# A two-layer decoder on one core: the order of weight folds, of expert address reads and of the second router

### Which function is being tuned?

```
# layer 1, cross attention (16 heads; ctx 4 x 512 x 64)
q_big = rope(einsum('bshk,hkq->bshq', x @ Wq.T, w_kc_q))      # 192 per head
kv_r  = rope(kv_c)                                            # 64
q_r, k_r = q_big @ W_qr[h], kv_r @ W_kr[h]                    # 64 each
attn  = softmax(q_r @ k_r.T)
out   = (attn @ kv_r) @ w_kc_kv[h] -> all heads @ Wo.T
# layer 1, experts (1024 tokens, 32 large experts of 96, 16 small of 128)
logits = x @ gate_w.T; sel = top_k(sigmoid(logits), 4)
w      = softmax(logits)[sel], normed to sum 1
large  = sum over the 4 of w * ((silu(x Wg[e]) * (x Wu[e])) Wd[e])
small  = the same with expert e // 2 of cWg, cWu, cWd
out    = large + 0.05 * small
```

### What does the change do?

Four edits, none of which adds or removes arithmetic. (1) Folds: the first four rotary folds stay in front; then come three query folds, rotary fold 4, three query folds, and so on, with four query folds behind rotary fold 7. VectorE copies in the same order. The wait for "x1q" stands ahead of the first query fold. (2) SyncE reads the two row addresses of step 0 after the tables are ready and ahead of the wait for the scatters. (3) TensorE makes the logits of part 1 ahead of the transpose of tile 6; ScalarE does the copies of 4 and 5, the scores of part 1, the copies of 6 and 7, the scores of part 2. (4) TensorE reads the large address of n+1 ahead of the down products of n-1 and the small one behind them.

```diff
+        def queries_folded(j):
+            return range(0) if j < 3 else range(3 * j - 9, H if j == NPAIR - 1 else 3 * j - 6)
...
+            sp.wait_ge(e_tabs, 1)
+
+            def row_address(i, h):
+                return sp.value_load(where[0:1, 2, 2 * i + h:2 * i + h + 1], min_val=0, max_val=DUMMY * P)
+
+            first = [row_address(0, h) for h in range(2)]
             sp.wait_ge(s_scat, 16 * NT * K1)
-            sp.wait_ge(e_tabs, 1)
...
-                    row = sp.value_load(where[0:1, 2, 2 * i + h:2 * i + h + 1], min_val=0, max_val=DUMMY * P)
+                    row = row_address(i, h) if i else first[h]
...
-                for g in range(NPAIR // 2):
-                    for v in range(2):
...
-                pe.wait_ge(ld["x1q"], 32)
-                for h in range(H):
...
+                for j in range(NPAIR):
+                    rotary(j // 2, j % 2)
+                    if j == 3:
+                        pe.wait_ge(ld["x1q"], 32)
+                    for h in queries_folded(j):
+                        query(h)
...
-                addresses(0)
+                large_address(0)
+                small_address(0)
...
                     if n + 1 < STEPS:
-                        addresses(n + 1)
+                        large_address(n + 1)
                     if n >= 1:
                         down(n - 1)
+                    if n + 1 < STEPS:
+                        small_address(n + 1)
...
+            logits_layer1(1)
             normed_turned(4, 6)
-            logits_layer1(1)
             normed_turned(4, 7)
             logits_layer1(2)
...
-                for g in range(NPAIR // 2):
-                    for v in range(2):
-                        copy(f, W2[:, v, 2 * g:2 * g + 2, :, :].rearrange("p g c d -> p (g c d)"), ps[6 + f % 2][:, 0:6 * DK])
+                for j in range(NPAIR):
+                    g, v = j // 2, j % 2
+                    copy(f, W2[:, v, 2 * g:2 * g + 2, :, :].rearrange("p g c d -> p (g c d)"), ps[6 + f % 2][:, 0:6 * DK])
+                    f += 1
+                    for h in queries_folded(j):
+                        copy(f, AQ[:, :, h * DQ:(h + 1) * DQ], ps[6 + f % 2][:, 0:2 * DQ].rearrange("p (c q) -> p c q", c=DC))
                         f += 1
...
-            for t in range(4, NT):
-                normed_turned(4, t)
+            for r in (1, 2):
+                for t in range(*HALVES[r]):
+                    normed_turned(4, t)
+                route_scores(r)
             experts_layer1()
```

More of the change, by code:

```diff
@@ L973, in fold_layer1, with rotary, query @@
                 pe.wait_ge(ld["x1fold"], 32)
-                for g in range(NPAIR // 2):
-                    for v in range(2):
[L976 to L987, removed]
-                pe.wait_ge(ld["x1q"], 32)
-                for h in range(H):
+                def rotary(g, v):
+                    dst, r = bank(), slice(64 * v, 64 * v + 64)
+                    for p in range(2):
+                        h = 2 * (2 * g + p)
+                        o = 3 * DK * p
+                        for c, hd, q0 in ((0, h, 0), (2, h + 1, 64)):
+                            pe.matmul(dst[:, o + c * DK:o + (c + 1) * DK], wqr_1[r, hd, q0:q0 + P],
+                                      wkr_1[r, hd, :], start=True, stop=True)
+                        for vv in range(2):
+                            rr, q0 = slice(64 * vv, 64 * vv + 64), 0 if v else P
+                            mm = pe.matmul(dst[rr, o + DK:o + 2 * DK], wqr_1[rr, h + v, q0:q0 + 64],
+                                           wkr_1[rr, h + v, :], start=True, stop=True)
+                    mm.then_inc(fold_mm, 1)
+                def query(h):
                     dst = bank()
@@ L1070, in rows_turned, with large_address, small_address @@
                     mm.then_inc(e_xt, 1)
-                def addresses(i):
+                def large_address(i):
                     at_large[i] = pe.value_load(where[0:1, 0, 2 * i:2 * i + 1], min_val=72 * 256, max_val=200 * 256 - 640)
+                def small_address(i):
                     at_small[i] = pe.value_load(where[0:1, 1, 2 * i:2 * i + 1], min_val=72 * 256, max_val=200 * 256 - 768)
@@ L1497, in fold_layer1 @@
                     f += 1
-                for g in range(NPAIR // 2):
-                    for v in range(2):
-                        copy(f, W2[:, v, 2 * g:2 * g + 2, :, :].rearrange("p g c d -> p (g c d)"), ps[6 + f % 2][:, 0:6 * DK])
+                for j in range(NPAIR):
[4 more added lines that the diff above has]
+                        copy(f, AQ[:, :, h * DQ:(h + 1) * DQ], ps[6 + f % 2][:, 0:2 * DQ].rearrange("p (c q) -> p c q", c=DC))
                         f += 1
-                for h in range(H):
-                    copy(f, AQ[:, :, h * DQ:(h + 1) * DQ], ps[6 + f % 2][:, 0:2 * DQ].rearrange("p (c q) -> p c q", c=DC))
-                    f += 1
             def rotated_queries(half):
@@ L1892, in experts_layer1 @@
             def experts_layer1():
-                route_scores(1)
-                route_scores(2)
                 def rows_turned(i):
```

### What did one profiled run look like?

One profiled execution on the slowest core, in us unless ns is written; L12 is line 12 of the kernel. 1 busy time (PEld: TensorE's weight loads), 2 busy tenths in 40 slices (PEclk: granted clock), 3 DMA queues, 4 the chain that ended last, 5 costly groups with the idle time before them and its releaser, 6 DMA issues.

```text
span 1337.4 us, 22874 instructions
## 1 busy us (share of the span) xinstructions
PE 1182.9 (88%) x7444; PEld 752.8 (56%) x7450; DVE 870.8 (65%) x2154; ACT 609.1 (46%) x1522; POOL 426.0 (32%) x569
## 2 busy tenths in 40 slices
PE   7687999899977887989999998999989992799995
PEld 3554665566753436646768435666336771466654
DVE  1587887765269898467763787665876744355553
ACT  1246777688263110247730016660237732466650
POOL 2152775454200000335540003440054424122232
PEclk9989999999987998989996999999989996899998
DMA  8054999000000100210002000000043035232215
GB/s 312 8 198 136 318 324 303 17 1 1 1 32 0 47 1 1 79 64 2 2 33 102 1 0 0 1 1 1 0 157 131 1 126 216 73 96 87 83 56 169
DMA packets 61170, 106.49 MB, mean 80 GB/s; under 512 B 5312, under 2 KB 49856, under 8 KB 57792
## 3 DMA queue, kind: packets, MB, share of 16 engines
q1 hardware_dynamic: 55040, 92.19, 20.3%
q0 software_dynamic: 3840, 10.75, 2.2%
q10 hardware_dynamic: 2176, 2.10, 0.5%
HBM read 57.44 MB, written 47.59 MB: 79 GB/s over the span
## 4 chain that ended last, share of the span: by engine, by line
PE 68%; DVE 19%; POOL 5%; issue 4%; DMA 2%; ACT 2%; SPq 0%; ACTq 0%; POOLq 0%; DVEq 0%
PE ps L751 9%; PE ps L740 7%; PE ps L1032 5%; PE ps L760 4%; PE ps L732 4%; PE ps L733 3%; PE ps L1089 3%; PE ps L1084 3%; POOL mem L1987 2%; PE ps L700 2%; PE ps L863 2%; PE ps L1107 2%; PE ps L1011 2%; PE ps L935 2%; DVE mem L1255 1%
## 5 line engine op out<-in xcount | busy, mean ns | idle before, releaser
L1987 POOL TENSOR_SCALAR mem<-mem 128x512 f32<-128x512 f32 x256 | 177.6, 698 | 310.0 <-DVE mem L1260 306.7
L1255 DVE TENSOR_REDUCE mem<-ps 128x1 f32<-128x512 f32 x256 | 175.3, 687 | 107.8 <-PE ps L733 99.5
L1786 ACT ACTIVATE mem<-ps,mem 128x512 f32<-128x512 f32 x256 | 177.0, 695 | 12.6 <-DVE mem L1255 8.9
L740 PE MATMUL ps<-mem 128*128 128x128 f32 x1024 | 159.8, 279 | 13.4 <-POOL mem L1987 12.6
L1779 ACT ACTIVATE mem<-ps 128x512 f32<-128x512 f32 x192 | 115.9, 605 | 92.0 <-PE ps L740 91.6
L740 PEld LDWEIGHTS ps<-mem 128*128 128x128 f32 x1024 | 118.8, 141 | 68.6 <-POOL mem L1987 49.6
L732 PE MATMUL ps<-rounded_at 128*128 128x512 f32 x256 | 124.5, 486 | 11.8 <-DVE rounded_at L1244 7.7
L751 PE MATMUL ps<-mem 128*64 128x256 f32 x1024 | 124.9, 386 | 2.4 <-ACT mem L1779 2.4
L1754 ACT ACTIVATE rounded_at<-ps 64x512 fp32r<-64x512 f32 x64 | 37.8, 591 | 180.3 <-PE ps L1013 169.2
L733 PE MATMUL ps<-rounded_at 128*128 128x512 f32 x256 | 102.5, 401 | 0.0
L1962 POOL TENSOR_SCALAR mem<-mem 128x1 f32<-128x1 f32 x48 | 9.5, 198 | 263.1 <-DVE mem L1195 248.9
(11 more groups left out here) (280 smaller groups left out, 2618.1 us busy)
## 6 DMA issues: line engine op xcount, KB each, us to landing
slots<-mem SPq DMA_DIRECT2D x15, 2312.0 KB, 9.8
mem<-in_f_w_dram SPq DMA_DIRECT2D x16, 1024.0 KB, 10.5
mem<-slots SPq DMA_DIRECT2D x96, 68.0 KB, 2.1
mem<-in_f_w_dram SPq DMA_DIRECT2D x24, 256.0 KB, 3.1
mem<-in_x_wq_dram SPq DMA_DIRECT2D x2, 2048.0 KB, 13.3
mem<-in_x_wo_dram SPq DMA_DIRECT2D x2, 2048.0 KB, 8.5
mem<-parts SPq DMA_DIRECT2D x8, 256.0 KB, 7.0
mem<-parts ACTq DMA_DIRECT2D x8, 256.0 KB, 7.6
```

Of the source, the lines that this page charges most:

```text
L740: mm = pe.transpose(ps[3 + j % 2][:, k * P:(k + 1) * P], PR[j % 6][:, k * P:(k + 1) * P], ident)
L1255: dve.tensor_reduce(nmax[:, i % 8:i % 8 + 1], ps[SB[lay][i % len(SB[lay])]][:, :], AX.X, ALU.max, negate=True)\
L1786: act.activation(PR[i % 6], ps[SB[lay][i % len(SB[lay])]][:, :], ACT.Exp, bias=nmax[:, i % 8:i % 8 + 1], accum_out=esum[:, i % 8:i % 8 + 1 ...
L1987: pool.tensor_scalar(PR[i % 6], PR[i % 6], rinv[:, i % 8:i % 8 + 1], 1.0, ALU.mult, ALU.mult)\
```

### What were the times without the change?

| | |
|---|---|
| median of 3 runs | 1339.19 us (1338.99 to 1341.48) |
| the profiled execution | 1339.69 us, of which span 1337.4 us |
| mean granted TensorE clock | 0.945 |
| busy: PE, DVE, ACT, POOL | 1182.9, 870.8, 609.1, 426.0 us |
| chain that ended last: PE, DVE, POOL, issue, DMA, ACT | 68, 19, 5, 4, 2, 2% |

### What happened to the run time?

Faster: a run takes 1.0% less time than it did.

The changed kernel takes 1325.03 us (median of 4 executions, 1323.97 to 1326.16), the kernel before on the same chip 1339.79 (4 executions, 1338.99 to 1341.48): ratio 0.9895, 95% interval 0.9882 to 0.9909. The profiled execution took 1324.37 us around a span of 1322.1, at a mean granted clock of 0.948. The forecast was 1325.2. The total is right to 0.2 us; its terms are not all right, and what they miss partly cancels. In the kernel before and in several others single executions come out 6 to 9 us above their median, and one of E9's 21 us above; only that one is left out of a ratio.

A forecast was written before the change was run, and what follows sets the result against it. Four limits were seen: low clock in folds, scatters then address reads, the router's waits, TensorE's alternating expert steps. 1339.69 - 6.7 - 1.35 - 0.35 - 6.0 + 0.4 - 0.5 for the median gave 1325.2 us; range 1321 to 1333.

The forecast's parts named there:

- Loads split: Experts' loop: one address load moved behind the down products makes 23 long steps short, 0.29 us each, 6.7 us less.
- The cover: Experts' loop: 0.6 us of time behind the down products hides the moved load; 0.4 by the skill's issue rate.
- second rival: Experts' loop: ScalarE or VectorE sets the step at 3.28 us, the 6.7 is gone, 1331.9 us; 0.12 with another rival.
- fourth rival: Experts' loop: the pause is a wait for turned activations, the split does nothing, 1331.9 us; 0.12 with another rival.
- Row addresses: SyncE before the second experts: two address reads leave the chain behind the last scatter, 1.35 us less.
- Router: Router of tiles 4 and 5: sigmoid 0.5 us earlier, 0.15 given back waiting for ranks, 0.35 us less.
- The bound of the prediction: Router: nothing gained if the copies cost the whole 0.5 us, about 0.5 lost if ranks come late, 0.5 at best.
- Folds: Second cross attention: alternated folds bring the high clock back during or right behind the first three query folds, 6.0 us less.
- first rival: Folds: the clock stays low through all the alternated folds, 6.0 us more instead of less, 1337.2 us; chance 0.10.
- two ends: Folds: clock back at the first query group, 6.0 us less, or never before the last four query folds, 6 more.
- allowance downstream: Experts' start: 0.4 us added because a late clock rise there could cost up to 1.5 us of gate products.
- third rival: Experts' loop: the moved load isn't hidden, 0.55 us more in each of 47 steps, 1357 us; chance 0.03.

The follow-up runs named there:

- E9: Changed kernel with the first three query folds already behind rotary fold 2 and one query fold left for the end: 1325.08 us, profiled execution 1331.25.
- E1: Kernel before with only the split of the address loads around the down products: 1332.67 us, ratio 0.9946.
- E7: Changed kernel with both address loads of the next step behind the down products: 1326.75 us, one execution.
- E6: Changed kernel with the small address read three times behind the down products instead of once: 1369.22 us, one execution.
- E10: Changed kernel with one more address load a step on ScalarE's sequencer, read and not used: 1333.15 us, one execution.
- E4: Kernel before with only the two first row addresses read ahead of the wait for the scatters: 1337.64 us, ratio 0.999.
- E3: Kernel before with only the router's new order on TensorE and ScalarE: 1340.25 us, ratio 1.0003.
- E5: Changed kernel with TensorE's ranks of tiles 4 and 5 ahead of the last logits instead of behind them: 1324.27 us, one execution.
- E2: Kernel before with only the alternated rotary and query folds: 1334.72 us, ratio 0.9959.
- E8: Changed kernel with the four output folds between the first rotary folds instead of ahead of them: 1324.83 us, ratio 0.988.
- E12: Changed kernel with ranks ahead of the last logits and an output fold in front of each of the first four rotary folds: 1322.33 us, ratio 0.9865.

### Why was the prediction right, step by step?

**Loads split (-6.7 forecast, -7.4 measured).** Right in mechanism and nearly in size. Before, two reads of 0.7 us stood between the issue of the gate products and that of the down products, and every second step the engine ran dry. E1 has the whole of it, E7 shows that only the order against the down products counts, E6 that the cover is real and small. Why only every second step of before ran dry, with the same two reads in each, no run asks. The size was low because the working took 0.29 from one step: a pair of steps took 6.55 us by the earlier trace rows and takes 2 x 3.12 = 6.24, so 0.31 a pair, 7.1 us in 23 pairs, and three of the long steps of before took 3.5. The mean fell from 3.258 to 3.101: 47 x 0.157 = 7.4.

**The cover.** Put at 0.6 us, measured at 0.35 to 0.44 (E6). What was missed is the hand-over from the read to the engine (0.16 in E6). The Trainium skill, "TensorE: Matmul & The Clock Gate" (Part 1), has the sequencer at about 62 ns for each MATMUL when it decodes in software, which would be 0.5 us for eight down products; the prediction's cover by that rule, 0.4, came near for another reason. The sequencer rows have 0.2 to 0.3 us from the down products' register work (1187.1) to the next read (1187.3), with eight products and eight weight loads issued between. The rule doesn't describe this kernel's stream. The same page's other case, products that go straight to the engine, fits it better, though no run here switches between the two.

**ScalarE or VectorE next (second rival, 0.12 with the fourth).** Gone: with steps of 3.12 the silu waited 3 times, and E10 shows some 0.4 us of room on ScalarE. "ScalarE had no slack in every second step" was a misreading that the trace of before could have settled; the same waits view has, over 1146 to 1310,

```profile
ACT mem L1911 <- PE ps L1110: 44.9, 44, 1.3
```

a microsecond in each step in which ScalarE waited for the down products ahead of its copy of weights. The fourth rival, a wait for activations, is refuted by E1.

**Row addresses (-1.35, measured -1.40; E4 -1.37).** Right; nothing of it was taken back.

**Router (-0.35, measured +0.02; E3 +0.03 in the stretch).** Wrong. The step that failed is "the last logits, which I put at 1 us". The table load did come 0.61 earlier, more than forecast. But the last logits took 1.91 us, with the clock at 0.50, after TensorE had had nothing to do for 3.66 us; those of part 1, 6 us earlier and at the high clock, take 1.08, and so did the last ones in the kernel before (1109.82), ahead of the fall of its clock. The ranks are queued behind them, and VectorE waits 0.67 for those. The bound of the prediction ("nothing if the copies cost the whole 0.5") held the value and not the cause. E5 confirms the cause by moving the ranks ahead: 0.63 us come out.

**Folds (-6.0, measured -5.45 in the profile, about -3.9 against other executions of the old order, -5.5 in E2's totals).** Right: the clock fell where it was forecast and came back in the first query group, as chosen. The 0.55 short of -6.0 is the high-clock part: three query folds were put at 1.57 + 0.64 = 2.21 us and take 2.42, since the third costs 0.85, its copy standing in the way as the others do; 3 x 0.21 = 0.63, less 0.2 from a rise a little sooner (the stretch to rotary fold 4 took 11.96 us, not 12.17), and 0.1 for the four rotary folds and the last four query folds. What the working couldn't see is that the profile of before was 1.5 us long at this place: a sum against one execution carries that. The first rival, low clock throughout, had 0.10. E9 shows that it was a real outcome, and near: with the queries one rotary fold earlier it came, in the one execution that was profiled. That the rise would come in the first group was a choice between two ends, not a working.

**The allowance downstream (+0.4).** Not needed: 6.69 us to the first down product after, 6.78 before; in the other profiles 6.44 to 6.98. One slip in the chances: faster, taken as all but the third rival, the last and half of the low clock, is 0.90 and not 0.91.

**What cancelled.** No term stood for the first 704 us (-1.74, and 702.4 to 705.0 in all profiled executions of the same code), for the middle (-0.53) or for the tail (+1.29). Together -1.0. Of the terms the folds gave 0.55 and the router 0.37 less than forecast, the loop 0.7 more, and the allowance of 0.49 wasn't used: -0.3. So the profiled execution is 1.3 us under its sum (1324.37 against 1325.7). The agreement to 0.2 us in the medians is luck on top of mostly right terms.

### What carries over to other kernels?

A register load on an engine's sequencer (0.7 us with its range check here) costs nothing only while what was issued ahead of it lasts; put it behind the issue of the longest work in the step, count the loads between two issues, and test the cover by adding loads until they show. When a small job is moved earlier, follow every engine to the next hand-over and price what it meets there at the clock that the engine will have after its idle time: here the last logits cost 1.91 us and not 1.08, and the whole gain was theirs. Cutting up a run of small products with denser ones kept the clock up in both profiles of it (E8, E12), but which cut does it was found by running it (E9), and one profile doesn't speak for every execution; take the order whose profile shows 1.00 throughout rather than the one that recovers in time.

### What was not expected of the hardware?

The clock stayed at its lower level for 20 us through three dense groups of 4.14 us each (E9, one execution), while in seven profiles of the order next to it one such group was enough. Sixteen instructions for the down products leave TensorE's sequencer in 0.2 to 0.3 us. Two address reads on either side of the down products or both behind them give the same step to 0.01 us, and two more behind them cost 0.95 a step. The load of the expert results in the tail took 4.3 to 10.3 us on the chain without any edit there, and the time from the last product to the end moved by only 1.4.
